# Eight-core attention, router and experts: gates applied in the slots, combination by identity matmuls, first slots reordered with filler matmuls, weight requests reordered

### What does this kernel compute?

```python
# per batch row: 2048 tokens, hidden 1024
q, k, v = x @ Wq, x @ Wk, x @ Wv            # 4 heads, DK 256, DV 512
gk = log_sigmoid(x @ Wgk + bgk) / 16
o = chunk_simple_gla(q, k, v, gk)           # gated linear attention
on = o * rsqrt(mean(o * o) + 1e-5) * gnorm_w
x1 = layernorm(x + (on * silu(x @ Wg)) @ Wo)

probs = softmax(x1 @ router_w)              # 8 experts
top_p, top_e = top_k(probs, 2)
# each token, for its two experts e with gates p:
y = p * (gelu(x1 @ w_in[e] + b_in[e]) @ w_out[e] + b_out[e])
out = layernorm(x1 + y_first + y_second)
```

### What was edited?

Each row of xrow gets 16 more columns that hold the token's gates for all eight experts as eight f32 numbers. VectorE makes them in every router tile and ScalarE's queue writes them. A slot reads its expert's gate out of the gathered row, VectorE adds the second bias in PSUM, and ScalarE scales by the gate and evicts. In the last stage TensorE sums xptm and the two gathered rows with identity matmuls in PSUM, VectorE takes mean and variance with bn_stats and bn_aggr, and both engines normalize out of PSUM. Filler matmuls stand between the last router steps, the second slot's first matmuls are moved ahead of the first slot's second ones, the gelu function is called once ahead of the slots, and the gathers and weight requests come in another order: before, a lane's next first weights were asked for after the second eviction of the slot ahead (v_y) and the request for that slot's second weights; now they are asked for ahead of both, as soon as the first bias of the lane's own slot is added (v_hb). In the attention one q eviction moves ahead of the rstd step.

```diff
-    xrow = nc.dram_tensor("xrow", [2048, 1024], BF16, kind="Internal").ap()
+    xrow = nc.dram_tensor("xrow", [2048, XROWF], F32, kind="Internal").ap()
...
+        CP = [[PA[:, 0:512], PA[:, 512:1024]], [PB[:, 0:512], PB[:, 512:1024]], [PC[:, :], PD[:, :]]]
...
-                    e.dma_start(out=xrow[cs(t - 1), :], in_=xpt[:, cs(t - 1, 1024)]).then_inc(s["d_xr"], 16)
+                    e.dma_start(out=xrow[cs(t - 1), 0:512], in_=xpt[:, cs(t - 1, 1024)].bitcast(F32)).then_inc(s["d_xr"], 16)
...
-                    out=XG[j % 10], out_offset=None, in_=xrow,
+                    out=XG[j % 10].bitcast(F32), out_offset=None, in_=xrow,
                     in_offset=bass.IndirectOffsetOnAxis(ap=TK[:, CHUNK[j]:CHUNK[j] + 1], axis=0)).then_inc(XGS[j % 10], 16)
 
             e.wait_ge(s["v_disp"], 1)
             e.wait_ge(s["d_xr"], 16 * NT)
+            for i in range(8):
+                e.wait_ge(s[f"d_g8{i}"], 32)
             e.wait_ge(s["v_xp"], NT)
             e.wait_ge(s["p_wo"], 2 * NT)
-            for j in range(4):
-                gather_x(j)
-            ahead = 4
+            gather_x(0)
+            e.wait_ge(s[f"c_pre{ORDER[0]}"], 32)
+            load_win(0)
+            gather_x(1)
+            load_wout(0)
+            ahead = 2
             for lane in range(3):
-                e.wait_ge(s[f"c_pre{lane}"], 32)
-                load_win(ORDER.index(lane))
-                load_wout(ORDER.index(lane))
+                if lane != ORDER[0]:
+                    e.wait_ge(s[f"c_pre{lane}"], 32)
+                    load_win(ORDER.index(lane))
+                    load_wout(ORDER.index(lane))
+                    gather_x(ahead)
+                    ahead += 1
+            NEXT = [next((n for n in range(j + 1, NS) if ORDER[n] == ORDER[j]), None) for j in range(NS)]
+            e.wait_ge(s["v_hb"], 1)
+            if NEXT[0] is not None:
+                load_win(NEXT[0])
             for j in range(NS):
-                nxt = [n for n in range(j + 1, NS) if ORDER[n] == ORDER[j]]
-                e.wait_ge(s["v_hb"], j + 1)
-                if nxt:
-                    load_win(nxt[0])
+                if j + 1 < NS:
+                    e.wait_ge(s["v_hb"], j + 2)
+                    if NEXT[j + 1] is not None:
+                        load_win(NEXT[j + 1])
                 while ahead < min(NS, 6 + 2 * j, j + 10):
                     if ahead >= 10:
                         e.wait_ge(s["p_mxt"], ahead - 9)
+                        e.wait_ge(s["v_gsl"], ahead - 9)
                     gather_x(ahead)
                     ahead += 1
                 e.wait_ge(s["v_y"], j + 1)
-                if nxt:
-                    load_wout(nxt[0])
+                if NEXT[j] is not None:
+                    load_wout(NEXT[j])
...
-                    e.wait_ge(s["v_cr"], t - 3)
+                    e.wait_ge(s["p_c"], t - 3)
...
+            def keep_warm(count):
+                for _ in range(count):
+                    e.matmul(PB[:, 512:1024], idbf[:, :], xpt[:, 0:512], start=True, stop=True)
...
+            e.wait_ge(s["v_s"], 4 * NT)
+            keep_warm(4)
             tok_mm(NT - 2)
+            keep_warm(10)
             xptr(NT - 1)
+            keep_warm(3)
             logits(NT - 1)
+            keep_warm(6)
             rank(NT - 1)
+            keep_warm(22)
             tok_mm(NT - 1)
             e.wait_ge(s["v_tk"], NT)
             e.wait_ge(s["v_sel"], 1)
             e.matmul(T0f[:, 0:NS], TL[:, 0:128], SEL[:, :], start=True, stop=True)
             e.matmul(T0f[:, NS:2 * NS], TL[:, 128:256], SEL[:, :], start=True, stop=True).then_inc(s["p_sel"], 1)
+            keep_warm(20)
             e.wait_ge(s["v_disp"], 1)
...
             hmm(0)
+            hmm(1)
             for j in range(NS):
                 e.wait_ge(s["a_h"], j + 1)
                 if j > 0:
                     e.wait_ge(s["a_ht"], j)
                 tr8(T0, HS[j % 2], 0).then_inc(s["p_ht"], 1)
-                if j + 1 < NS:
+                if 0 < j < NS - 1:
                     hmm(j + 1)
                 if j + 2 < NS:
                     xtr(j + 2)
                 e.wait_ge(s[f"d_wo{ORDER[j]}"], 16 * (STEP[j] + 1))
                 e.wait_ge(s["a_ht"], j + 1)
                 if j > 0:
-                    e.wait_ge(s["v_y"], j)
+                    e.wait_ge(s["a_y"], j)
...
+            def add_x(t):
+                if t < 2:
+                    e.wait_ge(s["v_hb"], NS)
+                elif t == 2:
+                    e.wait_ge(s["a_y"], NS)
+                else:
+                    e.wait_ge(s["v_cx"], t - 2)
+                    e.wait_ge(s["a_cx"], t - 2)
+                for half in range(2):
+                    e.matmul(CP[t % 3][half], idbf[:, :], xpt[:, t * 1024 + half * 512:t * 1024 + half * 512 + 512],
+                             start=True, stop=False)
+
+            def add_y(t):
+                for k in range(2):
+                    e.wait_ge(s[f"d_yg{k}{t % 4}"], 16 * (t // 4 + 1))
+                    for half in range(2):
+                        i = e.matmul(CP[t % 3][half], idbf[:, :], YG[k][t % 4][:, cs(half, 512)],
+                                     start=False, stop=(k == 1))
+                i.then_inc(s["p_c"], 1)
+
+            add_x(0)
+            for t in range(NT):
+                add_y(t)
+                if t + 1 < NT:
+                    add_x(t + 1)
...
+            def gate_row(t):
+                e.wait_ge(s["v_g8"], t + 1)
+                e.dma_start(out=xrow[cs(t), 512:XROWF],
+                            in_=G8[:, cs(t % 8, 8)]).then_inc(s[f"d_g8{t % 8}"], 16)
...
+                if NPRE <= n < NT:
+                    q_out(n, 0)
                 if t > 0:
                     rstd(t - 1)
                 if NPRE <= n < NT:
-                    q_out(n, 0)
                     q_out(n, 1)
...
+            e.activation(t4[:, :], t4[:, :], AF.Gelu_apprx_tanh)
+            gate_row(NT - 1)
+            def y_out(j):
+                e.wait_ge(s["v_gsl"], j + 1)
+                e.wait_ge(s["v_y"], j + 1)
+                if j >= 2:
+                    e.wait_ge(YSS[j % 2], 16 * (j // 2))
+                g = gsl[:, j % 4:j % 4 + 1]
+                e.activation(YB[j % 2][:, 0:512], PC[:, :], AF.Copy, scale=g)
+                e.activation(YB[j % 2][:, 512:1024], PD[:, :], AF.Copy, scale=g).then_inc(s["a_y"], 1)
...
+                    y_out(j - 1)
+            y_out(NS - 1)
...
-            def square_sum(t):
-                st = cst4[t % 3]
-                e.wait_ge(s["v_cr"], t + 1)
-                e.drain()
-                e.activation(S[:, 0:1024], CR[t % 3], AF.Square, accum_out=st[:, 1:2])
-                e.activation(st[:, 2:3], st[:, 0:1], AF.Square, scale=1.0 / 1024).then_inc(s["a_csq"], 1)
-
-            square_sum(0)
+                if j > 0:
+                    y_out(j - 1)
+            y_out(NS - 1)
+
             for t in range(NT):
                 st = cst4[t % 3]
                 e.wait_ge(s["v_cvar"], t + 1)
-                e.activation(st[:, 5:6], st[:, 4:5], AF.Ln, bias=epsv[:, 0:1])
-                e.drain()
-                e.activation(st[:, 6:7], st[:, 5:6], AF.Exp, scale=-0.5).then_inc(s["a_crs"], 1)
-                e.drain()
-                e.activation(st[:, 7:8], st[:, 3:4], AF.Copy, scale=st[:, 6:7])
+                e.activation(st[:, 15:16], st[:, 13:14], AF.Ln, bias=epsv[:, 0:1])
+                e.drain()
+                e.activation(st[:, 16:17], st[:, 15:16], AF.Exp, scale=-0.5).then_inc(s["a_crs"], 1)
+                e.drain()
+                e.activation(st[:, 17:18], st[:, 14:15], AF.Copy, scale=st[:, 16:17])
                 if t >= 3:
                     e.wait_ge(OOUT[t % 3], 16 * (t // 3))
                 e.drain()
-                e.activation(CO[t % 3][:, 0:512], CR[t % 3][:, 0:512], AF.Identity,
-                             bias=st[:, 7:8], scale=st[:, 6:7]).then_inc(s["a_cx"], 1)
-                if t + 1 < NT:
-                    square_sum(t + 1)
+                e.activation(CO[t % 3][:, 0:512], CP[t % 3][0], AF.Identity,
+                             bias=st[:, 17:18], scale=st[:, 16:17]).then_inc(s["a_cx"], 1)
...
-                e.tensor_scalar(gate[:, 2 * r:2 * r + 2], ex8[:, 0:2], sm[:, 1:2], None,
-                                ALU.mult, ALU.bypass)
+                e.tensor_scalar(gate[:, 0:2], ex8[:, 0:2], sm[:, 1:2], None, ALU.mult, ALU.bypass)
+                if r >= 8:
+                    e.wait_ge(s[f"d_g8{r % 8}"], 16)
+                e.drain()
+                e.tensor_scalar(G8[:, cs(r % 8, 8)], Mk[:, 0:8], gate[:, 0:1], None, ALU.mult, ALU.bypass)
+                e.drain()
+                e.scalar_tensor_tensor(G8[:, cs(r % 8, 8)], Mk[:, 8:16], gate[:, 1:2], G8[:, cs(r % 8, 8)],
+                                       ALU.mult, ALU.add).then_inc(s["v_g8"], 1)
...
+                if j >= 4:
+                    e.wait_ge(s["a_y"], j - 3)
```

(107 more changed lines are left out.)

### Where does the old version spend its time?

How to read it: one execution, slowest core, us unless ns; L and a number is a source line. 1 busy time by engine, 2 the same in 40 slices (tenths; PEclk the granted TensorE clock), 3 DMA queues, 4 the chain that set the end, 5 groups by cost and what they waited for, 6 DMA issues and landing times.

```text
span 1122.2 us, 18484 instructions; the slowest of 8 cores (1092.9 to 1122.2 us)
## 1 busy us (share of the span) xinstructions
PE 927.1 (83%) x5462; PEld 475.0 (42%) x5570; DVE 557.0 (50%) x1386; ACT 434.6 (39%) x865; POOL 269.6 (24%) x316
## 2 busy tenths in 40 slices
PE   3976999999999999999999953897979979998200
PEld 1432454455555555555555421453544535554000
DVE  1231766766557655755566544242433424333486
ACT  1212555555454545454545520221221222221276
POOL 6000112123201110111011115243342424221482
PEclk9996999999999999999999975898998989998755
DMA  9999999999999999991100746136392662218396
GB/s 132 168 181 172 124 125 120 114 132 133 131 142 105 129 140 127 106 130 43 30 29 1 251 148 211 58 94 226 108 351 83 202 216 66 61 45 355 105 282 231
DMA packets 49279, 157.28 MB, mean 140 GB/s; under 512 B 14304, under 2 KB 14560, under 8 KB 46624
## 3 DMA queue, kind: packets, MB, share of 16 engines
q0 software_dynamic: 34640, 110.43, 57.1%
q1 hardware_dynamic: 14544, 45.67, 12.2%
HBM read 342.98 MB, written 60.56 MB: 360 GB/s over the span
## 4 chain that ended last, share of the span: by engine, by line
PE 53%; DMA 11%; ACT 9%; DVE 9%; issue 9%; DVEq 3%; ACTq 3%; POOL 1%; another core or an unknown queue 1%; POOLq 0%; SPq 0%
PE PA L447 16%; PE PA L562 6%; PE PD L765 5%; PE PC L764 5%; DMA BIG<-wit,WORK 5%; DMA WORK<-x 4%; PE PA L742 3%; PE T L415 3%; PE PA L740 3%; PE PB L742 3%; PE PB L740 3%; ACT WORK L839 2%; DMA BIG<-wq 2%; DVEq L980 1%; ACT BIG L945 1%
## 5 line engine op out<-in xcount | busy, mean ns | idle before, releaser
L447 PE MATMUL PA<-BIG,xptm 128*128 128x512 bf16 x1491 | 359.5, 386 | 44.8 <-DMA BIG<-wq 19.4
L447 PEld LDWEIGHTS PA<-BIG,xptm 128*128 128x128 bf16 x1536 | 147.2, 100 | 208.6 <-issue 60.0
L562 PE MATMUL PA<-BIG,WORK 128*128 128x512 bf16 x494 | 121.7, 386 | 1.4 <-issue 0.6
L765 PE MATMUL PD<-BIG,WORK 128*128 128x512 bf16 x312 | 118.2, 379 | 2.6 <-ACT WORK L940 1.6
L349 POOL TENSOR_SCALAR WORK<-iota_s,pk 128x128 bf16<-128x128 bf16 x32 | 19.5, 611 | 380.6 <-DVE pk L1132 379.7
L936 ACT ACTIVATE WORK<-WORK 128x1024 bf16<-128x1024 f32 x39 | 41.2, 1057 | 179.8 <-DVE WORK L1319 157.2
L764 PE MATMUL PC<-BIG,WORK 128*128 128x512 bf16 x292 | 110.7, 379 | 0.0
L366 POOL DMA_INDIRECT BIG<-wot,WORK x39 | 38.6, 990 | 190.0 <-DVE WORK L1334 189.1
L740 PE MATMUL PA<-BIG,WORK 128*128 128x512 bf16 x151 | 63.8, 422 | 17.6 <-DMA BIG<-wit,WORK 17.6
L1333 DVE TENSOR_TENSOR WORK<-PC,BIG 128x512 bf16<-128x512 f32 x39 | 27.0, 692 | 85.5 <-PE PD L765 85.5
L940 ACT ACTIVATE WORK<-T 128x1024 bf16<-128x1024 bf16 x39 | 39.9, 1023 | 75.6 <-PE T L415 75.6
(11 more groups left out here) (219 smaller groups left out, 1575.6 us busy)
## 6 DMA issues: line engine op xcount, KB each, us to landing
wit<-win POOLq DMA_DIRECT2D x8, 2048.0 KB, 123.4
wot<-wout POOLq DMA_DIRECT2D x8, 2048.0 KB, 136.5
yrow<-WORK SPq DMA_DIRECT2D x39, 256.0 KB
out<-BIG SPq DMA_DIRECT2D x16, 512.0 KB
WORK<-x SPq DMA_DIRECT2D x15, 512.0 KB, 13.4
BIG<-wit SPq DMA_DIRECT2D x3, 2304.0 KB, 11.3
BIG<-wot SPq DMA_DIRECT2D x3, 2304.0 KB, 17.9
xptm<-xt POOLq DMA_DIRECT2D x16, 256.0 KB, 56.1
```

Of the source, the lines that this page charges most:

```text
L447: i = e.matmul(dst, x_chunk(n, c), W[:, base + cs(c, 512).start:base + cs(c, 512).stop], start=(c == 0), stop=(c == 7))
L562: i = e.matmul(PAH[half], ogT[:, cs(cc)], W3[:, cc * 1024 + half * 512:cc * 1024 + half * 512 + 512], start=(cc == 0), stop=(cc == 15))
L765: i = e.matmul(PD[:, :], hc, wout_of(j, c * 1024 + 512, 512), start=(c == 0), stop=(c == 7))
```

### How long did it take before?

| of the profiled execution, slowest core | value |
|---|---|
| its own time | 1123.77 us |
| span of the slowest core (others 1092.9 to 1117.6) | 1122.2 us |
| TensorE matmul busy | 927.1 us (83%) |
| VectorE busy | 557.0 us (50%) |
| ScalarE busy | 434.6 us (39%) |
| last stage, 1060 to 1122 us: DMA share, TensorE busy | 0.76, 0.00 us |
| router's last tile and dispatch | about 668 to 688 us |
| slots | about 688 to 1047 us |

### Did it help?

New time over old: 0.9653, so faster.

The changed kernel took 1088.11 us, median of four runs (1086.31 to 1090.1). Against the kernel before the ratio is 0.9653, 95% interval 0.9633 to 0.9673. The slowest core's span fell from 1122.2 to 1087.2 us.

A forecast was written before the change was run, and what follows sets the result against it. The prediction took three places on the slowest core's path, with the last stage set by the engines and attention bound by TensorE. It summed 1124 - 7 - 20 - 11 + 1 = 1087 us and predicted 1088 us, range 1068 to 1122.

The forecast's parts named there:

- the start of the slots: From TensorE's wait for a weight request through the first slots' matmuls: fillers, reordering, earlier request and table load, minus 7 us.
- the later slots: TensorE's 23.8 us of waits for first weights in the slots shrink through the earlier request: minus 20 us, less contention.
- the last stage: Final stage, 3.7 us a tile set by the engines, falls to 2.9: 12 us, less 1 for longer eviction, minus 11.
- the attention: Attention stays bound by TensorE; small gate operations and queue writes there cost 0 to 3 us, plus 1 in the sum.
- four stalls shortened by 4.5 us each: In the slots, the request comes 4.5 us sooner at four stalls of the chain: 18 us.
- 4 us of clock: In the slots, matmuls behind a shrunken stall stay at 0.38 us: perhaps 4 us more.
- 3 by the fillers: At the start of the slots, fillers keep the 0.38 us pace over sixteen matmuls: 3 us.
- 3.5 by the second slot's matmuls moved ahead: At the start of the slots, the second slot's matmuls fill idle time behind the first slot: 3.5 us.
- 1.5 by the earlier request and table load: At the start of the slots, the earlier weight request and table load give about 1.5 us.
- 0.5 for the gates: The gates add about 0.5 us to the router's last tile.
- the floor of 2.8 us a tile: In the last stage, the DMA share of 0.76 puts a floor at 2.8 us a tile.
- The rival that weight transfers would only collide with each other: In the slots, weight loads collide and give nothing; part of the slower case, about 1142 us, chance 0.03 for slower.

### Why the time was predicted well, and which terms were mis-sized

**The main cause is the earlier request for first weights.** With the requests alone put back in the changed kernel, the ratio to the kernel before is 0.9833 instead of 0.9653 (20 us); with the new order of requests alone in the kernel before, it is 0.9762 (27 us). Before, GpSimd asked for a lane's next first weights 6.0 us behind that lane's bias, after the other slot's second eviction; such a transfer takes 10 to 19 us, and TensorE ran dry in front of first weights, 25.1 us in all on core 3. Now it asks 0.76 us behind the bias, and 3.9 us of these waits are left where the order alone was changed. The rest of the gain, 12 to 19 of 39 us (0.0347 of 1123.61) by the two runs, is read from the stages of the traces; neither the new last stage nor the reordered first slots was run alone.

The prediction was 1088 us, and 1088.11 us was measured. That it came so near is luck: its terms were off in both directions and cancelled. On the slowest cores (core 6 before, core 2 after) the start of the slots gave 2.0 us instead of 7, the later slots 24.0 instead of 20, the last stage 6.0 instead of 11, and the attention gave 3.0 us where a cost of 1 was put down; that is 35.0 us where 37 was forecast.

- **The slots were to give 20 us**, by four stalls shortened by 4.5 us each, 4 us of clock, and something off for contention. The mechanism is the right one. The order alone took 25.1 us off the slots of the core where they were longest, and 20.6 us on the mean of the cores. On that core the request left 5.2 us sooner, not 4.5; four times that is 21, and the waits for first weights fell by 21.2 us. Waits for second weights took 3.5 us of it back, which is the 17.75 us of idle time that went. The clock was undersized: matmul time fell by 7.35 us at the same count. Behind a stall of the kernel before that ended at 1030.36 us on core 6, for example, thirteen matmuls ran at the lower clock (0.58 to 0.63 us each), and such stretches went with the stalls.
- **The start of the slots was to give 7 us**: 3 by the fillers, 3.5 by the second slot's matmuls moved ahead, 1.5 by the earlier request and table load, less 0.5 for the gates (7.5, put down as 7). Within the first slots the reordering and the table load ahead gave 6.2 us (20.7 to 14.5 us for the same work on core 3, and as much on the mean of the cores). The fillers gave nothing: without them the ratio was 0.9634, against 0.9653, and the first matmul runs at 0.63 us either way. The step that failed is that the first gather would be asked for as soon as its indices are there; the sum has no term for anything else. It also waits for the last write of gates, 4 KB that is issued 7 us behind 4.6 MB of preloads and lands 10 to 13 us later, just when they have landed. So the slots' first matmul comes 12.5 us after the dispatch instead of 9.4 us, the fillers run out, and the clock falls to its lower level while TensorE stands (3.6 us ahead of the first transpose and 2.0 us ahead of the second on core 3). With that write put ahead of the preloads, and the last 128 tokens' gates left out for it, the distance is 8.5 to 8.8 us on seven cores and the first matmul takes 0.38 us on all eight. Start and first slots together gave 6.2 - 3.1 = 3.1 us on the mean of the cores, not 7.
- **The last stage was to give 12 us less 1.** It gave 7.1 us (75.6 to 68.5). That engines set its pace before is right: VectorE's passes repeat every 3.67 us with 0.24 us idle between the tiles. The failed term is the floor of 2.8 us a tile, taken from a DMA share of 0.76. That share was a mean over a window that includes the ramp at the start and the drain at the end: in the steady 40 us it was already 0.90 at 3.7 us a tile (eleven tiles in 40.65 us), which puts the floor at 0.90 x 3.7 = 3.3 us. Measured after: 3.36 us a tile (first to last aggregate 1030.25 to 1080.65 us, fifteen steps) at a share of 0.96 to 0.98. Six output buffers in place of three changed nothing (66.5 us for the stage, 66.7 us with three), so it is the transfers that bound the stage now. The Trainium skill, page "DMA: Bandwidth & Descriptors", section "Issuing engines are not separate DMA queues", says that DMAs started from different engines run on the same 16 DMA engines; by it gathers and stores share one capacity, and the trace agrees, with one share of 0.98 for both.
- **The attention was to cost 0 to 3 us** for the gate work. It gave 2.4 us instead. The sum put the q eviction that moved ahead of the rstd step at nothing, and that is the cause seen in the trace. The largest sum of TensorE's waits from 250 to 660 us on core 3 of the kernel before, ten waits for that eviction, has no counterpart after:

```profile
PE PA L447 <- ACT WORK L810: 6.1, 10, 0.8
```

  Runs on one chip bear the gain out: the dispatch ended at 684.8 us (mean of the cores) in the kernel with the old attention and the new request order, which has these waits (6.1 us), and at 680.3 and 680.0 us in two with the new attention (requests put back, which has none of them; six output buffers). That eviction alone was not run, so that it is the cause is argued from the wait, not shown by an experiment.

In sum, by the means of the cores: -2.4 + 3.1 - 24.8 - 7.1 = -31.2 us, where the 24.8 us of the slots hold the 6.2 us of the first ones.

The rival that weight transfers would only collide with each other was small: with the new order alone, 3.5 us of waits for second weights came up on core 3 beside 21.2 us of waits for first weights that went. In the full change it is 6.4 us there, and a transfer of second weights of 13.38 us stands on the slowest core's chain.

### What carries over to other kernels?

Look in the program order of the queue that asks for weights: a request that needs only a buffer's last reader should not stand behind another slot's later wait. Read a throughput floor from the steady part of a stage, not from a share that includes its ramps. Before a small write is put in front of a gather, look what large transfer is under way when it is issued; here, moving the large one only moved the delay to the gather, while the write issued ahead of it landed in 1.4 us.

### What did the runs show of the hardware?

A 4 KB write of 128 pieces landed 1.4 us after its issue with no preload under way, and 10.1 to 13.2 us after it with two preloads of 2.3 MB each issued 7 us before, although the preloads came from another engine's queue. The second preload of core 2 in the changed kernel, its issue and its time to landing:

```profile
669.79 0.38 SPq L258 DMA_DIRECT2D BIG<-wot  x1
...
BIG<-wot SPq DMA_DIRECT2D x1, 2304.0 KB, 19.8
```

It landed at 689.6 us, and the small write, issued at 676.62 us, at 689.8. So it is on the other cores: in the four kernels that issue the two in this order, on the 28 cores whose trace has both landings, the small write landed 0.1 to 0.3 us behind the second preload, whether that left it 7.5 or 13.2 us on the way.

The Trainium skill, page "DMA: Bandwidth & Descriptors", section "Queues, rings and completion order", says that each of the 16 DMA engines takes turns between queues by packets, but also that the write which signals completion lands only after every earlier write of that engine, across its queues. By the turns alone the small write would be expected early, long before the preload ends; the 28 landings agree with the second sentence. Whether the 4 KB themselves had been written earlier and only the signal was late, no run shows.

The first gather took 3.3 us when it was asked for behind the preload's end. Beside the preload it took 10.64 us on core 2, and landed within 0.2 us of the preload's own landing (694.55 and 694.75 us).

In these kernels the fillers held the clock only where they reached up to the real work. With 3.60 us of idle time behind them on core 3 the first eight transposes still took 0.61 us, but after 2.01 us more of it the next eight took 1.01 us and the first matmul 0.63 us; with no idle time ahead of the first eight and 1.55 us ahead of the next, both took 0.61 us and the first matmul 0.38 us.
